# A decoder layer with a mixture of experts: zero products in the opening, later gate steps, first expert tiles in two sets, and no 256-column fillers in the self-attention

## The diff under test

- Opening: PE issues seven products of 512 columns of zeros (kbd) before it waits for the front loads. POOL waits for the four normalised rows before it zeroes vx, vxt, vf and the rest. The warm products behind the first sums are 13 instead of 8.
- Cross-attention: gate steps 16 to 19 stand behind the last maximum, 20 to 24 behind the copies of the short keys. PE transposes the first token group ahead of the head transposes, the second where the first was, and the others behind the projection.
- Self-attention: the fillers of 256 columns are gone.
- End: the tiles are placed in five sets (2, 2, 4, 4 and 3 tiles), the first from `slot_f` itself; the offsets for the others are made behind the second. The last two groups' second biases have places of their own in vf, whose use is over, and their loads wait for no addition. Additions for groups 0 and 1 of the last batch stand together ahead of `end_step(B - 2, 0)`. SP stores batch 2's last group ahead of the loads of tiles 4 to 7.

```diff
@@ -136,13 +136,15 @@
 MISC = 256
 TURN_BANKS = (5, 6, 7, 5)
 RANK_BANK = 6
-PLACE_BANKS = (1, 2, 4, 1)
-PLACES_BEHIND = (1, YG + 1, 2 * YG + 1)
+
+PLACES = ((0, 2), (2, 4), (4, 8), (8, 12), (12, NT))
+PLACE_BANKS = (1, 2, 4, 1, 2)
+PLACES_BEHIND = {0: 1, 2: 2, 5: 3, 9: 4}
 OUT_AFTER = 12
 W_AHEAD = 2
 RANKS_AT = 9
-GATE_AT = ((1, 2), (3, 4), (5, 6), (7, 8), (9, 10), (11, 12), (13,), (14,), (15,), (), (16, 17), (18, 19), (20, 21),
-           (22, 23), (24,), ())
+GATE_AT = ((1, 2), (3, 4), (5, 6), (7, 8), (9, 10), (11, 12), (13,), (14,), (15,), (), (), (), (), (), (), ())
+GATE_BEHIND = ((16, 17, 18, 19), (20, 21, 22, 23, 24))
 
 
 MOE_GAPS = (("w0", 0), ("w1", 0), ("w2", 0), ("w3", 1), ("w4", 1), ("w5a", 1), ("w5b", 1), ("w6", 0),
@@ -226,9 +228,14 @@
     return RANK_BANK if p < B - 1 else 0
 
 
+def b2_place(n):
+
+    return n % 2 if n < NG * B - 2 else 2 + n % 2
+
+
 def b2_loads(n):
 
-    return sum(min(YG, NT - YG * (m % NG)) for m in range(n % 2, n + 1, 2))
+    return sum(min(YG, NT - YG * (m % NG)) for m in range(n + 1) if b2_place(m) == b2_place(n))
 
...
@@ -427,6 +434,13 @@
                 return wp[:, i, first:last]
             first, last = [S + WP * (i - WSLOTS) + c for c in (first, last)]
             return px[:].rearrange("p i h s -> p (i h s)")[:, first:last]
+
+        def biases(n, first, last):
+
+            place = YG * b2_place(n)
+            if place < 2 * YG:
+                return b2r[:, place + first:place + last, :]
+            return vf[:].rearrange("p t h c -> p (t h c)").rearrange("p (j d) -> p j d", d=D)[:, place - 2 * YG + first:place - 2 * YG + last, :]
 
         def a_scores(t):
...
                 sp.dma_start(weights(n, 0, WP),
                              experts_in[bass.DynSlice(e, 1)].rearrange("e p c -> (e p) c")).then_inc(w_in[w_slot(n)], 16)
                 g = NG * p + i // YG
-                if g >= 2:
+                if g >= 2 and b2_place(g) < 2:
                     sp.wait_ge(k["y_out"], g - 1)
-                sp.dma_start(b2r[:, YG * (g % 2) + i % YG, :],
+                sp.dma_start(biases(g, i % YG, i % YG + 1)[:, 0, :],
                              w["L0_ffn_b2"][bass.DynSlice(e, 1)].rearrange("e d -> (e d)").partition_broadcast(P),
-                             ).then_inc(b2_in[g % 2], 16)
+                             ).then_inc(b2_in[b2_place(g)], 16)
 
             def load_tokens(p, g):
@@ -568,9 +582,9 @@
                     for i in range(YG):
                         load_expert(B - 1, i)
                     keep_y(p, NG - 2)
+                    keep_y(p, NG - 1)
                     for i in range(YG, WSLOTS + WMORE):
                         load_expert(B - 1, i)
-                    keep_y(p, NG - 1)
                 else:
                     for g in range((NT - ahead) // YG, NG):
                         keep_y(p, g)
@@ -586,6 +600,7 @@
             pool.wait_ge(k["front_loaded"], 16 * N_FRONT_LOADS)
             pool.wait_ge(k["ln_var0"], 1)
             pool.tensor_tensor(rstd[:, 0, :], ve[:, 0, :], exponent, ALU.pow).then_inc(k["ln_rstd0"], 1)
+            pool.wait_ge(k["ln_hat0"], T)
             for tile in (vx, vxt, vf):
                 pool.memset(tile[:], 0.0).then_inc(k["zeroed"], 1)
...
@@ -709,14 +724,19 @@
                                              bias=weights(n, 2 * FF + c, 2 * FF + c + 1))
                     ins.then_inc(k["h_act"], 1)
 
-            def tokens_turned(p, groups=range(NG)):
-
-                for g in groups:
+            def turned_copy(first, last, turned):
+
+                act.activation(xT[:, P * first:P * last], turned[:, 0:P * (last - first)], ACT.Identity,
+                               bias=cols[:, ROW_BE1:ROW_BE1 + 1], scale=cols[:, ROW_G1:ROW_G1 + 1]).then_inc(k["xT_ready"], 1)
+
+            def tokens_turned(p):
+                for g in range(NG):
                     act.wait_ge(k["xs_turned"], NG * p + g + 1)
-                    width = min(S, NT * P - S * g)
-                    turned = bank[(TURN_BANKS if p < B - 1 else PLACE_BANKS)[g]]
-                    act.activation(xT[:, S * g:S * g + width], turned[:, 0:width], ACT.Identity,
-                                   bias=cols[:, ROW_BE1:ROW_BE1 + 1], scale=cols[:, ROW_G1:ROW_G1 + 1]).then_inc(k["xT_ready"], 1)
+                    turned_copy(YG * g, min(YG * (g + 1), NT), bank[TURN_BANKS[g]])
+
+            def tokens_placed(i):
+                act.wait_ge(k["xs_turned"], NG * (B - 1) + i + 1)
+                turned_copy(*PLACES[i], bank[PLACE_BANKS[i]])
 
             def a_exps(n):
...
@@ -933,12 +953,12 @@
                 for g in label if p == B - 1 else gap_groups(label):
                     n = NG * p + g
                     dve.wait_ge(k["y_part"], NT * p + min(YG * (g + 1), NT))
-                    dve.wait_ge(b2_in[n % 2], 16 * b2_loads(n))
+                    dve.wait_ge(b2_in[b2_place(n)], 16 * b2_loads(n))
                     if n >= 2:
                         dve.wait_ge(y_kept[n % 2], 16 * (n // 2))
                     width = min(YG, NT - YG * g)
                     dve.tensor_tensor(ysb[:, n % 2, 0:width, :], bank[y_bank(p, g)].rearrange("p (j d) -> p j d", d=D)[:, 0:width, :],
-                                      b2r[:, YG * (n % 2):YG * (n % 2) + width, :], ALU.add).then_inc(k["y_out"], 1)
+                                      biases(n, 0, width), ALU.add).then_inc(k["y_out"], 1)
 
             def normalise_heads(t, b, i, heads_bank):
                 dve.wait_ge(k["o_turned"], T * (2 * b + i) + t + 1)
@@ -1179,6 +1199,9 @@
                             gate_step(p, i)
                     if u in X_GAP_AT:
                         add_biases(p - 1, X_GAP_AT[u])
+                if p >= 0:
+                    for i in GATE_BEHIND[0]:
+                        gate_step(p, i)
                 for g in range(1, G):
                     dve.wait_ge(k["x_q2_mm"], G * n + g + 1)
                     dve.tensor_copy(q2st[:, g, :], bank[XQ2_BANKS[g]]).then_inc(k["x_q2_dve"], 1)
@@ -1187,6 +1210,9 @@
                 for hh in range(HG):
                     dve.tensor_copy(ktail[blk(hh), :, BLK * hh:BLK * hh + KT0],
                                     kbd[blk(hh), :, hh, P:KC]).then_inc(k["x_ktail"], 1)
+                if p >= 0:
+                    for i in GATE_BEHIND[1]:
+                        gate_step(p, i)
                 if n + 1 < B:
                     dve.wait_ge(k["x_loaded"], 16 * (n + 2))
                     ln_stats(0, xin)
@@ -1324,17 +1350,21 @@
                 cross(n)
                 self_attention(n)
                 tail(n)
-            def place_tokens(g):
-
+            def place_tokens(i):
+
+                first, last = PLACES[i]
+                g = first // YG
+                at = slot_at[:, g, :] if g else slot_f[:]
+                columns = slice(P * (first - YG * g), P * (last - YG * g))
                 if g == NG - 1:
-                    dve.wait_ge(k["xs_turned"], NG * (B - 1) + 1)
-                for t in range(T):
-                    own.inc(dve.tensor_scalar(placing[g][:, t, :], slot_no, slot_at[:, g, t:t + 1], None, ALU.is_equal))
+                    dve.wait_ge(k["xs_turned"], NG * (B - 1) + 2)
+                for t in range(T):
+                    own.inc(dve.tensor_scalar(placing[g][:, t, columns], slot_no[:, columns], at[:, t:t + 1], None, ALU.is_equal))
                 for t in range(T):
                     if t == 0:
                         own.wait()
-                    ins = dve.scalar_tensor_tensor(placing[g][:, t, :], slot_no, slot_at[:, g, T + t:T + t + 1],
-                                                   placing[g][:, t, :], ALU.is_equal, ALU.add)
+                    ins = dve.scalar_tensor_tensor(placing[g][:, t, columns], slot_no[:, columns], at[:, T + t:T + t + 1],
+                                                   placing[g][:, t, columns], ALU.is_equal, ALU.add)
                 ins.then_inc(k["placing_ready"], 1)
 
             gate_step(B - 1, 1)
@@ -1344,21 +1374,22 @@
             for i in range(2, 24):
                 gate_step(B - 1, i)
             own.wait()
-            for g in range(NG):
-                own.inc(dve.tensor_scalar(slot_at[:, g, :], slot_f[:], -float(S * g), None, ALU.add))
             gate_step(B - 1, 24)
             dve.wait_ge(k["slots_loaded"], 16)
             place_tokens(0)
+            place_tokens(1)
+            for g in range(1, NG):
+                own.inc(dve.tensor_scalar(slot_at[:, g, :], slot_f[:], -float(S * g), None, ALU.add))
+            own.wait()
             for label in LAST_GAPS[:4]:
                 add_biases(B - 2, label)
-            place_tokens(1)
+            place_tokens(2)
             for label in LAST_GAPS[4:]:
                 add_biases(B - 2, label)
-            place_tokens(2)
             place_tokens(3)
-            add_biases(B - 1, (0,))
+            place_tokens(4)
+            add_biases(B - 1, (0, 1))
             end_step(B - 2, 0)
```

(42 more changed lines are left out.)

6 lines of the change are left out of this document (3 added, 3 removed).

## What the kernel has to compute

```python
x = x + attn(layernorm(x), Wk, Wq, Wv)                 # causal, one head
x = x + xattn(layernorm(x), ctx, ctx, mask, ...)       # 16 heads of 8, 154 keys
x = x + ffn(layernorm(x), ...)

# ffn: 16 heads of 8 with rope over 512 keys, then the experts
x1 = layernorm(x + attn_out, g1, be1)
topk_p, topk_i = top_k(softmax(x1 @ Wg + bg), 2)
h = gelu(x1 @ W1[e] + b1[e])                           # 128 -> 512
y = h @ W2[e] + b2[e]                                  # 512 -> 128
out = layernorm(x1 + sum(weight * y), g2, be2)
```

## Baseline

| | us |
|---|---|
| median of 3 runs | 706.97 |
| lowest, highest | 704.19, 717.64 |
| profiled execution | 712.63 |
| its span | 710.8 |
| mean granted clock of TensorE | 0.958 |

### One profiled run, no edit

One profiled execution on the slowest core, in us unless ns is written; L12 is line 12 of the kernel. 1 busy time (PEld: TensorE's weight loads), 2 busy tenths in 40 slices (PEclk: granted clock), 3 DMA queues, 4 the chain that ended last, 5 costly groups with the idle time before them and its releaser, 6 DMA issues.

```text
span 710.8 us, 11259 instructions
## 1 busy us (share of the span) xinstructions
PE 628.3 (88%) x4110; PEld 394.7 (56%) x4118; DVE 457.2 (64%) x1119; ACT 347.3 (49%) x617; POOL 121.2 (17%) x121
## 2 busy tenths in 40 slices
PE   4899899998898999999898999999899999779940
PEld 2564454446655664378636744478546644468930
DVE  4673588937934878557827768677627698387214
ACT  0415126873044458765154558764336488534510
POOL 5100200001050200011223300030406000310423
PEclk9999999999989999999899989999999999997975
DMA  6400000001043540004251640011353600138751
GB/s 200 116 0 1 1 0 2 1 1 38 1 154 99 154 145 1 1 1 120 87 165 46 181 114 1 1 49 50 104 160 116 192 22 1 30 97 249 224 130 41
DMA packets 45086, 55.00 MB, mean 77 GB/s; under 512 B 4346, under 2 KB 35432, under 8 KB 45032
## 3 DMA queue, kind: packets, MB, share of 16 engines
q1 hardware_dynamic: 43240, 50.61, 24.5%
q0 software_dynamic: 1792, 3.67, 1.6%
HBM read 46.73 MB, written 7.54 MB: 76 GB/s over the span
## 4 chain that ended last, share of the span: by engine, by line
PE 61%; DVE 22%; issue 5%; POOL 4%; ACT 4%; DMA 3%; SPq 1%; POOLq 0%; DVEq 0%; ACTq 0%
PE banks L1775 10%; PE banks L1761 6%; PE banks L1406 4%; PE banks L1420 4%; PE banks L1740 4%; PE banks L1382 3%; DVE nm L1173 3%; PE banks L1722 3%; DVE hat L927 3%; PE banks L1657 2%; PE banks L1655 2%; PE banks L1674 2%; PE banks L1668 2%; POOL yg L632 2%; POOL rstd L600 2%
## 5 line engine op out<-in xcount | busy, mean ns | idle before, releaser
L1237 DVE TENSOR_REDUCE nm<-banks 128x1 fp32r<-128x512 f32 x256 | 160.4, 684 | 28.6 <-PE banks L1740 24.0
L880 ACT ACTIVATE px<-banks 128x1024 f32<-128x1024 f32 x128 | 128.7, 1025 | 30.2 <-PE banks L1761 28.4
L600 POOL TENSOR_TENSOR rstd<-ve,misc 128x4 f32<-128x4 f32 x19 | 19.5, 1026 | 437.1 <-DVE ve L921 437.1
L708 ACT ACTIVATE hT<-banks,wp 128x128 f32<-128x128 f32 x216 | 61.6, 370 | 64.8 <-PE banks L1406 64.7
L1775 PE MATMUL banks<-px,vf 128*32 128x256 f32 (+1 forms) x832 | 78.4, 449 | 2.8 <-ACT px L880 1.2
L1740 PE MATMUL banks<-kst,qst 32*128 32x512 f32 x256 | 77.6, 502 | 1.6 <-ACT kst L853 0.8
L1406 PE MATMUL banks<-xT,wp 128*128 128x128 f32 x432 | 60.7, 285 | 8.5 <-DMA wp<-in_experts 5.5
L1406 PEld LDWEIGHTS banks<-xT,wp 128*128 128x128 f32 x432 | 54.5, 196 | 15.7 <-issue 9.5
L1420 PE MATMUL banks<-wp,hT 128*128 128x128 f32 x432 | 58.7, 279 | 2.1 <-ACT hT L708 2.1
L1761 PE MATMUL banks<-q2st,kst 32*128 32x512 f32 x256 | 59.6, 502 | 0.1
L1420 PEld LDWEIGHTS banks<-wp,hT 128*128 128x128 f32 x432 | 53.6, 194 | 3.5 <-ACT hT L708 2.7
(11 more groups left out here) (278 smaller groups left out, 1043.8 us busy)
## 6 DMA issues: line engine op xcount, KB each, us to landing
wp<-in_experts SPq DMA_DIRECT2D x54, 514.0 KB, 4.2
b2r<-in_L_ffn_b SPq DMA_DIRECT2D x60, 64.0 KB, 4.0
px<-in_experts SPq DMA_DIRECT2D x6, 514.0 KB, 4.8
expert_rows<-xs SPq DMA_DIRECT2D x12, 256.0 KB, 4.3
xs<-expert_tokens SPq DMA_DIRECT2D x9, 256.0 KB, 2.9
msk<-in_mask SPq DMA_DIRECT2D x4, 308.0 KB, 3.2
xin<-in_x SPq DMA_DIRECT2D x4, 256.0 KB, 2.9
ot<-in_const_sel SPq DMA_DIRECT2D x1, 1024.0 KB, 5.1
```

Of the source, the lines that this page charges most:

```text
L708: ins = act.activation(hT[:, n % 2, c * P:(c + 1) * P], bank[h_bank(p, i)][:, c * P:(c + 1) * P], ACT.Gelu, bias=weights(n, 2 * FF + c, 2 ...
L880: act.activation(px[:, c % 2, 2 * i:2 * i + 2, :], banks[:, 4 + 2 * i:6 + 2 * i, :], ACT.Exp, scale=SCALE_H).then_inc(k["f_exp"], 1)
L1237: dve.tensor_reduce(nm[:, t, g, BLK * hh:BLK * hh + 1], bank[s1_bank(g, t, i)], AX.X, ALU.max, negate=True).then_inc(k["f_max"], 1)
```

## On the chip

Run time went down by 2.8%.

The changed kernel takes 684.89 us (median of four runs, 683.26 to 689.07); the kernel before took 705.74 beside it. The ratio is 0.972, with a 95% interval of 0.966 to 0.978: faster. Now and then an execution of any of these kernels runs much longer at a lower granted clock (727.91 us the kernel before, 828.47 us at 0.661 the kernel with the gate steps alone), and the ratios leave such executions out. The forecast was 687.4 with a range of 680 to 698. The profiled execution took 684.35 us, with a span of 682.6 against 710.8, so 28.3 us less, where the sum had forecast 25.2. The table cuts both spans at the same events.

What follows compares the result with a forecast made beforehand. TensorE (61% of what ended last) and VectorE (22%) bound the kernel, so edits pay where one waits. 1.6 + 5.7 + 4.5 + 7.6 = 19.4 off 712.63 gives 693.2; minus 5.8 of clock, 687.4 us; range 680 to 698.

Steps and rivals of the forecast that it cites:

- Opening, 1.6 forecast: Start of the program: later memsets 0.6 us, five more warm products 1.0 us, zero products 0.
- memset term: Opening: memsets wait for the normalised rows, so key and query products start earlier; at most 0.7 us won, 0.6 taken.
- the warm products' 1.0 us: Opening: five more products behind the first attention sums shorten TensorE's idle time and should keep the clock; 1.0 us, else 0.
- Gate steps, 5.7: Cross-attention: moving steps 16 to 24 from between the last row maxima saves 1.9 us in each of three batches.
- the rival of the late tokens: Cross-attention: token reload comes 4.4 us later, fits by 0.7 and 2 us; each us of miss costs one, three times.
- The clock in cross-attention, 5.8: Behind the last maxima of batches 1 and 2: two falls to half clock, 2.9 us each, counted as gone.
- From the median instead: Whole kernel, cross-check: median 706.97 us minus 19.4, with the clock falls of a usual run, gives 687.6 us.
- Fillers, 4.5: Self-attention's main part: removing fillers saves 3.3 us over four batches and 1.2 in batch 3's last group; 2 to 9.
- rival (c): More than the sum: zero products' clock lasts (1.8 us), batch 2's main-part fall (2.5 us) does not recur; 683.1 us, chance 0.13.
- The end, 7.6: Last tiles: stall gone 7.9 us, second placing set plus 1.0, later second tile minus 1.3; from 4 to 9.
- rival (b): End bound by its transfers, first tiles' weights late; it gives 3 us instead of 7.6; 692.0 us, chance 0.14.
- rival (d): Main part: slower, since the fillers kept the clock and falls could repeat without them; 721 us, chance 0.05.

Runs made afterwards that it cites:

- the one with loads first: Changed kernel with spare bias places given to groups 12 and 13, plus loads of tiles 4 and 5 ahead of a store of group results: 683.54 us.

## Afterwards

### Why the prediction was right, and where it was not

In all four parts the waits that the edits were to end did end. Three steps were not as put: the warm products, the clock behind the last maxima, and VectorE as the pace of the main part. That the total came out within 3.1 us is in part luck, since their errors have both signs.

**Opening, 1.6 forecast.** The profiled pair shows 2.4, but the same opening took from 38.72 to 41.55 in eight traces, and the kernel before's opening 41.10 and 40.76 in two. By means the gain is 1.0. The memset term (0.6) was about right: products at 10.7 to 11.0 instead of 11.3, and 11.9 when the wait is taken away. The zero products at 0 fit the rows, within half a microsecond, and the reason given (a raised clock is lost in the wait until 10.41) is what three of the eight traces show. In the other five it was not up by 7 us. The Trainium skill, "TensorE: Matmul & The Clock Gate", section "Why this matters for your kernels", advises to warm the engine up first; the seven zero products gave nothing here that a time or a trace shows. Its Part 1 says that the number of slow products at the start varies from run to run, and the eight traces agree: the clock came up for good at 13.5 us in one and at 17.2 in another. The step that failed is the warm products' 1.0 us: "shorten the idle time to about 1.5 us and should keep the clock". The idle time was 1.6 us as worked out, and the clock fell all the same in seven traces of eleven, worth 0.3 to 0.4 us on average, not 1.0. The changed kernel's own profile was one of the four lucky ones; alone it would have confirmed the step. Nineteen products, which leave 0.23 us of idle time, did in their trace what thirteen were forecast to do.

**Gate steps, 5.7.** 5.9 in the profiled pair, 6.0 with the edit undone, 5.9 with the edit alone. The forecast's own intervals give that too: 5.51 - 3.55 is 1.96 a batch, 5.9 in all, and 1.9 was taken. The cover for the moved steps was real. That the token turns fit "by 0.7" was too hopeful: in seven of the twelve traces with gathered steps, TensorE waits in batch 1 for the first token group, as here in the one with loads first:

```profile
212.16 0.66 PE L1430 MATMUL banks<-eye,xs 128*128 128x128 f32 x4 [1.02 <-DMA xs<-expert_tokens]
```

It costs 0.3 to 0.8 us in such an execution (here 27.03 us instead of 26.38 to the first maximum of the main part), and it is the rival of the late tokens at a small price. In the changed kernel's own trace that wait is not there, and a fall of the clock from 221.72 to 225.14 took 0.6 instead.

**The clock in cross-attention, 5.8.** The profiled pair shows 6.2, and still the step failed as it was put: "the clock fell to a half just behind" was read as a consequence of the waits in that place, from one trace. With the waits restored the falls came elsewhere. What survives is that spread gate steps bring more time at half clock, with about 4.5 us beside the maxima in the edit alone and 8 in the edit undone (2.3 of these in the opening, where nothing was edited). Why they do, and why the falls come 65 us later, stays open. The other error was in the cross-check: "From the median instead" counted nothing for the clock. The medians are 22.1 us apart (706.97 to 684.89), where the other terms sum to 19.4 as forecast, and to 18.7 as measured: 1.0 + 5.9 + 5.5 + 5.9, and 0.4 ahead of the last slots. The remaining 3.4 us (2.2 against the median of 705.74) are put down to the clock by elimination, which is argued and not shown.

**Fillers, 4.5.** 5.5, in the profiled pair as with the edit undone. The step that failed is "in most steps VectorE is the pace (four maxima of 0.655 are the 2.62 us of a step) and the filler is free". VectorE was not at its own pace. With fillers fourteen maxima start 0.65 us apart ((9.14 - 0.68) / 13), without them eight start 0.60 apart ((4.87 - 0.68) / 7). The single records of batch 1 show that 0.65 is a mean: most maxima start 0.60 or 0.61 us behind the last one in both kernels, but with fillers every fourth starts 0.83 behind it. That is a wait of 0.23 us for TensorE in each step, which the timeline joins to busy time. In sixteen maxima VectorE lost 1.5 us to such waits with fillers (three of 0.23, one of 0.19, one of 0.62) and 1.0 without them (0.29 and 0.74). So sixteen maxima gave 0.5 us, not the 0.31 of one visible wait, and nearly all of it (0.4) in the steps where the filler was taken to be free. At the shifted queries the sign that the forecast named, an idle time of 0.2 in place of 0.53, did not come: the rows show 0.65 there. In batch 3's last group the gain was 0.6, not 1.2. That batch 2's fall (2.6 us, rival (c)) did not come back is no work of the fillers: the kernel with them has 63.69 us there.

**The end, 7.6.** 5.9. The stall was forecast at 7.9 and is worth 7.5: with one set of tiles, as before, and four bias places, the end takes 46.23 us against 53.71 (undone beside two sets, it cost 9.0). The mis-sized term is the two sets, forecast at -1.3 + 1.0 = -0.3 and measured at -1.6 (47.80 against 46.23). The delay of the second tile was right to 0.1 us (its start moved from 10.7 us behind the start of the slots to 12.0), but the placing products that were to run in the wait did not save the 1.0, since TensorE stood 4.65 us idle there, its clock fell, and the next two groups of products took 1.54 and 1.92 us instead of 1.06. This is the mechanism of rival (b), at about a third of its price (the end came out 1.7 short, where the rival had 4.6).

**The sum.** By the profiled pair the terms miss by +0.8 (opening), +0.2 (maxima), +0.4 (the clock behind them), +1.0 (fillers), +2.6 (batch 2's fall), -1.7 (end), -0.6 and +0.4 (two stretches that were not forecast): +3.1 on 25.2. The profiled pair flatters the change besides: the kernel before was profiled at 712.63 us, 5.7 above its median, and the changed one with an opening 1.2 us under the mean of eight.

Slower, rival (d), did not come: in the main parts of the twelve traces with gathered gate steps, ten of them without fillers, the clock did not fall once. (Its 172 us of main parts are 250 by the table, so it set its bar too high.) The table of the Trainium skill, "TensorE: Matmul & The Clock Gate", section "Why this matters for your kernels", asks only that long idle gaps be avoided, and these twelve traces agree. The trace with spread gate steps does not: there the clock fell in three main parts with TensorE busy for 10.8 of 12 us and no wait of it above 0.75 us in the 14 us before. So "by the page (d) cannot occur" went too far. Part 1 of the same page also tells of a kernel in which short idle times between groups of products were enough for the clock to swing.

### What to carry to other kernels

Price the removal of a wait in an in-order queue by the next thing at which that queue stands: of 4.65 us for the second tile 3.0 were won, of 2.9 behind the store 1.2. A "busy" engine whose operations start further apart than they can is waiting, so compare the distances of the starts, one by one, before calling it the pace: a mean of 0.655 us hid three starts of 0.60 and one of 0.83. And take nothing about the clock from one trace: several kernels that share a stretch give as many samples of it, and here they turned a confirmed term into one that failed seven times in eleven.

### What the hardware showed that was not expected

In the first 15 us the printed clock is not to be trusted, since there is no record of it before the first change and 1.00 is printed all the same. In the kernel before, the window from 10.70 to 14.40 us reads 1.00, while four products of 512 columns took 3.78 us from 11.27 on, against 1.98 at full clock; only traces in which the clock had risen and fallen again show a lower one (0.62 for that window in the changed kernel). Durations tell the clock there.

Products of zeros brought the clock up (1.98 us for the four products behind sixteen of them), but not reliably at the start: seven of them had done it by 7 us in three traces of eight. And a fall of 3.4 us costs by its place: 1.1 us in a main part, 0.6 at 221 us of the program.
